# Zero matmuls ahead of the first direct product, a reordered direct block and a shorter last addition, in an eight-core transformer layer

### What is the reference?

```python
def reference(x, wq, wk, wv, wo, q_norm_w, k_norm_w, W_r, W_k, W_v, mu_r, mu_k):
    # x is (4, 4096, 1024); every weight has 1024 input columns; eps 1e-5 in the layer norm
    xn = _layernorm(x)
    # attention: 16 query heads, 4 key/value heads of 64, window of 16 tokens back, ALiBi bias
    q, k, v = xn @ wq.T, xn @ wk.T, xn @ wv.T
    q, k = _rmsnorm(q, q_norm_w), _rmsnorm(k, k_norm_w)
    attn = softmax(q k^T / 8 + bias, masked to rel in [-16, 0])
    a = (attn @ v) @ wo.T
    # channel mixing: each token is mixed with the token before it
    xr = mu_r * xn + (1 - mu_r) * xn_prev
    xk = mu_k * xn + (1 - mu_k) * xn_prev
    f = sigmoid(xr @ W_r) * (square(relu(xk @ W_k)) @ W_v)
    return x + a + f
```

### Which lines change?

Three things are changed. Six matmuls of 512 columns, `onesd` by the zeros in `pbuf[1]`, are put on PE between the statistics of the first half and the first direct step; they write `psC`, which is overwritten afterwards. The second half of the direct block has its steps (0, 0) and (1, 1) in other places, so that the quadrants end in the order 1, 0, 3 (steps counted 5, 6, 7) where they ended 0, 3, 1; the slots of the ring and the copies out of `psX` follow. In the very last block, DVE adds `U2` to the output of quadrant (0, 1) while PE still works, and then adds PE's last product straight to the output; POOL's addition and its semaphore are left out there, and the last store waits for DVE.

```diff
--- before.py
+++ after.py
@@ -49,14 +49,14 @@
 
 
 
-DIRECT = [(0, 0), (2, 0), (1, 1), (3, 1), (2, 0), (0, 0), (3, 1), (1, 1)]
+DIRECT = [(0, 0), (2, 0), (1, 1), (3, 1), (2, 0), (1, 1), (0, 0), (3, 1)]
 HW = HALO + TILE // 2
 
 
 def seg_done(o):
 
 
-    return {0: 5, 2: 7, 5: 6}.get(o, 0) if o < SEG else o + 1
+    return {0: 6, 2: 5, 5: 7}.get(o, 0) if o < SEG else o + 1
 
 
 def _mask(first):
@@ -242,6 +242,7 @@
         s_v, s_ksq, s_qsq, s_rrows = sem("s_v"), sem("s_ksq"), sem("s_qsq"), sem("s_rrows")
         s_exp, s_pt, s_o = sem("s_exp"), sem("s_pt"), sem("s_o")
         g_stage, g_x = sem("g_stage"), sem("g_x")
+        v_last = sem("v_last")
 
         def sync_program(SY):
             for i in range(8):
@@ -311,6 +312,8 @@
                 c = 4 * m + 2 * (j - J_O)
                 if (m, n) == (0, 0):
                     SY.wait_ge(v_c11, 4 * t + j - J_V + 1)
+                elif (t, j, m, n) == (NT - 1, J_O + 1, 0, 1):
+                    SY.wait_ge(v_last, 1)
                 else:
                     SY.wait_ge(g_stage, 3 * (4 * t + j - J_V) + {(1, 1): 1, (1, 0): 2, (0, 1): 3}[m, n])
                 SY.dma_start(out=yout3[:, c:c + 2, TILE * t + 256 * n:TILE * t + 256 * n + 256],
@@ -533,6 +536,9 @@
 
             for h, (mean, msq) in enumerate(((psX[:, 0:256], psX[:, 512:768]), (psB[:, 0:256], psC[:, 0:256]))):
                 if h == 1:
+
+                    for i in range(6):
+                        T.matmul(psC[:, 0:512], onesd[:, :], pbuf[1][:, :], start=True, stop=True)
                     direct(0)
                 T.wait_ge(v_fold, 2 * h + 1)
                 T.matmul(mean, onesd[:, :], XK3[:, 4, 256 * h:256 * h + 256], start=True, stop=True)
@@ -711,10 +717,10 @@
                 if bi == 0:
                     if s == 6:
                         V.wait_ge(t_seg, 6)
+                        V.tensor_copy(K3[:, :, HW:KW], psX[:, 0:512].rearrange("p (c t) -> p c t", c=2)).then_inc(v_c22, 1)
+                        V.wait_ge(t_seg, 7)
                         V.tensor_copy(VT3[:, 0, HW:KW], psX[:, 512:768]).then_inc(v_c21, 1)
                         V.tensor_copy(VT3[:, 1, HW:KW], psX[:, 768:1024]).then_inc(v_c12, 1)
-                        V.wait_ge(t_seg, 7)
-                        V.tensor_copy(K3[:, :, HW:KW], psX[:, 0:512].rearrange("p (c t) -> p c t", c=2)).then_inc(v_c22, 1)
                     return
                 if s in (0, 2) and not (s == 2 and staged):
                     return
@@ -739,9 +745,17 @@
                 elif s == 4:
                     V.tensor_tensor(C22V if staged else out_view(j, 1, 1), shaped(C22V), shaped(B3),
                                     op=ALU.add).then_inc(v_c22, 1)
+                    if bi == NB * NT - 1:
+
+                        dst = out_view(j, 0, 1)
+                        V.wait_ge(g_x, 8 * NT)
+                        V.tensor_tensor(dst, dst, U2V, op=ALU.add)
                 elif s == 5:
                     V.tensor_tensor(S1V if staged else out_view(j, 1, 0), shaped(S1V), shaped(C3),
                                     op=ALU.add).then_inc(v_c21, 1)
+                elif bi == NB * NT - 1:
+                    dst = out_view(j, 0, 1)
+                    V.tensor_tensor(dst, dst, B3, op=ALU.add).then_inc(v_last, 1)
                 else:
                     V.tensor_tensor(U2V if staged else out_view(j, 0, 1), shaped(U2V), shaped(B3),
                                     op=ALU.add).then_inc(v_c12, 1)
@@ -1117,6 +1131,8 @@
                                             op=ALU.add).then_inc(g_x, 1)
                     else:
                         for done, m, n, st in ((v_c22, 1, 1, C22V), (v_c21, 1, 0, S1V), (v_c12, 0, 1, U2V)):
+                            if bi == NB * NT - 1 and (m, n) == (0, 1):
+                                break
                             dst = out_view(j, m, n)
                             G.wait_ge(done, bi + 1)
                             G.tensor_tensor(dst, dst, st, op=ALU.add).then_inc(g_stage, 1)
```

### Where does the old version spend its time?

The page is one execution under the profiler, slowest core; times in us unless marked ns, Lnnn a source line. Parts: engine busy times, 40 slices in busy tenths (PEclk is TensorE's granted clock), DMA queues, the critical chain, the costliest instruction groups (busy, mean ns, idle before and its releaser), DMA issues.

```text
span 1210.1 us, 18556 instructions; the slowest of 8 cores (1196.7 to 1210.1 us)
## 1 busy us (share of the span) xinstructions
PE 1176.3 (97%) x6806; PEld 1000.9 (83%) x6806; DVE 637.3 (53%) x764; ACT 262.2 (22%) x365; POOL 133.1 (11%) x84
## 2 busy tenths in 40 slices
PE   4989989999999999999999999999999999999998
PEld 4878778887888888888888888888888888888887
DVE  5757567777851345565762154565565244534241
ACT  2012225320001224431001113542000112353100
POOL 0000000044220000003420000002422000000231
PEclk9999999999999999999999999999999999999999
DMA  6374784454774574454566476345466448446441
GB/s 178 126 258 130 179 250 160 149 210 147 229 240 157 151 247 139 122 193 139 169 180 242 140 209 191 123 129 199 143 192 185 137 135 257 141 128 202 141 139 53
DMA packets 73943, 206.85 MB, mean 171 GB/s; under 512 B 8960, under 2 KB 19712, under 8 KB 73856
## 3 DMA queue, kind: packets, MB, share of 16 engines
q1 hardware_dynamic: 72672, 205.61, 54.3%
q10 hardware_dynamic: 1184, 0.07, 0.1%
HBM read 172.09 MB, written 33.55 MB: 170 GB/s over the span
## 4 chain that ended last, share of the span: by engine, by line
PE 91%; DMA 4%; DVE 2%; SPq 1%; DVEq 1%; issue 1%; POOLq 0%; ACT 0%; ACTq 0%
PE psC L447 35%; PE psB L447 24%; PE psA L447 23%; PE psX L465 2%; PE psZ L487 2%; PE psY L475 2%; DMA rr<-p 1%; DMA rbuf<-rr 1%; PE psX L520 1%; PE psZ L493 1%; DVEq L860 1%; DMA xbuf<-xin 1%; SPq L306 1%; SPq L297 0%; DMA ring<-w_raw 0%
## 5 line engine op out<-in xcount | busy, mean ns | idle before, releaser
L447 PE MATMUL psC<-t,ring 128*128 128x256 f32 x2064 | 472.3, 382 | 9.6 <-DVE vtbuf L714 5.0
L447 PEld LDWEIGHTS psC<-t,ring 128*128 128x128 f32 x2064 | 391.5, 191 | 71.0 <-issue 18.6
L447 PE MATMUL psB<-t,ring 128*128 128x256 f32 x688 | 158.4, 384 | 0.0
L447 PEld LDWEIGHTS psB<-t,ring 128*128 128x128 f32 x688 | 130.6, 192 | 21.7 <-issue 4.0
L447 PE MATMUL psA<-xnbuf,ring 128*128 128x256 f32 x608 | 137.9, 380 | 0.0
L447 PEld LDWEIGHTS psA<-xnbuf,ring 128*128 128x128 f32 x608 | 114.6, 190 | 15.8 <-issue 0.7
L958 ACT COPY s1buf<-psA 128x512 f32<-128x512 f32 x43 | 25.2, 585 | 437.4 <-PE psA L447 348.2
L738 DVE TENSOR_TENSOR c22buf<-s1buf,psC 128x512 f32<-128x512 f32 x43 | 29.6, 688 | 143.6 <-PE psC L447 143.2
L1109 POOL TENSOR_TENSOR rbuf<-rbuf,xrbuf 128x512 f32<-128x512 f32 x8 | 10.1, 1266 | 861.0 <-DVE rbuf L731 861.0
L726 DVE TENSOR_TENSOR u2buf<-s1buf,psC 128x512 f32<-128x512 f32 x43 | 29.6, 688 | 133.8 <-PE psC L447 132.0
L447 PE MATMUL psB<-xnbuf,ring 128*128 128x256 f32 x304 | 68.7, 379 | 0.0
(11 more groups left out here) (183 smaller groups left out, 1230.2 us busy)
## 6 DMA issues: line engine op xcount, KB each, us to landing
ring<-w_raw SPq DMA_DIRECT2D x132, 512.0 KB, 4.2
ring<-w_sum SPq DMA_DIRECT2D x132, 512.0 KB, 4.0
w_sum<-ring SPq DMA_DIRECT2D x44, 512.0 KB, 4.4
rbuf<-rr SPq DMA_DIRECT2D x32, 256.0 KB, 6.9
xrbuf<-xin SPq DMA_DIRECT2D x16, 512.0 KB, 7.5
yout<-rbuf SPq DMA_DIRECT2D x32, 256.0 KB, 4.3
xbuf<-xin SPq DMA_DIRECT2D x6, 1024.0 KB, 9.0
aux<-w_raw SPq DMA_DIRECT2D x11, 512.0 KB, 6.2
```

What stands on the lines that cost most here:

```text
L447: mm = T.matmul(out, w[:, 256 * ch + 128 * co: 256 * ch + 128 * co + 128], mov[ch], start=(s in (0, 1, 4) and ch == 0 and co == 0), stop=( ...
```

### How fast was the old version?

| what | value |
|---|---|
| time, median of 3 runs | 1209.53 us (1207.62 to 1288.01) |
| time of the profiled execution | 1211.66 us |
| span of the profiled execution (slowest core, core 3) | 1210.1 us |
| spans of the eight cores | 1196.7 to 1210.1 us |
| PE matmuls busy | 1176.3 us, 97% of the span |
| DVE, ACT, POOL busy | 637.3, 262.2, 133.1 us |
| chain that ended last, by engine | PE 91%, DMA 4%, DVE 2% |

### What did the forecast say?

PE was taken to bound the kernel, busy 97% of the span. Gains of 5.0 + 1.75 + 0.3 + 1.4 = 8.45 us, less 1.5 us, gave 1202.5 us, between 1199 and 1207 in 8 cases of 10.

### What happened to the run time?

Faster: a run takes 0.84% less time than it did.

The changed kernel took 1198.7 us (median of 4 runs) where the kernel before took 1209.91 us beside it. The ratio is 0.9916, with a 95% interval of 0.9903 to 0.993: 10.2 us less, between 8.5 and 11.7 us. The profiled execution took 1200.98 us; its slowest core is core 5 (before it was core 3), with a span of 1199.4 us.

A forecast was written before the change was run, and what follows sets the result against it.

The forecast's parts named there:

- The rival: In the held-load run: copy order or earlier keys' quadrant is the cause; wait under 2 us, time within 2 us; no chance given.
- 5.0 us of waiting: After the direct block, before segment 8: PE's wait goes because the load is free at the fifth count; 5.0 us.
- 1.75 us of slow restart: Segment 8, after PE's wait: 5.38 us against segment 7's 3.62; this excess goes too, 1.75 us.
- The six matmuls of zeros: Before the first direct step: it runs at full speed, but nearly all 1.4 us becomes a wait; 0.3 us left.
- the way to be slower: Zeros outlast the 5.7 us gap, earlier loads collide with the next input, a late norm restarts PE slowly; near 1213 us.
- The last addition: At the kernel's end: POOL's addition of 1.26 us and hand-over of 0.14 us leave the chain; 1.4 us.
- the 1.5 us taken off for gains given back in tile 0: Tile 0: later waits for norms (3.9 us) and a weight sum (2.2 us) may take back gains; 1.5 us deducted.

### Why the prediction came out as it did

**The main cause of the 10.2 us is one load that leaves earlier.** The operand that DVE needs for the first weight sum of the next block is loaded into a ring slot that one of the eight direct steps at the start of the kernel reads. Before, this step was the last of eight, so the load left after the block, DVE idled for 7.00 us, and PE waited 5.00 us for DVE's copies (`vtbuf`) and then ran the next segment, segment 8, in 5.38 us instead of 3.62. With its step moved two places forward the load leaves while PE still works (49.66 us, in the profiled execution), and both losses are gone. The new order alone took the kernel from 1208.54 to 1201.23 us (6.8 us by the ratio); the complete change with only this load held back to its old place took 1208.0 us, where without the hold it takes 1198.7 us. The rival, that the order of the copies or the earlier end of the keys' quadrant did it, is ruled out by the latter, which kept both and still lost the gain.

**The size of this step was right.** The prediction gave it 5.0 us of waiting and 1.75 us of slow restart, 6.75 us. The mean of eight cores from PE's first statistics to the transposes behind segment 8 fell from 53.40 to 46.55 us with the new order alone, 6.85 us. Its parts were 4.5 us of waiting (start of segment 7 to start of segment 8, 8.10 to 3.63) and 2.3 us in segment 8 (5.93 to 3.64): on the mean core the wait was shorter and the restart longer than on the core that the prediction read. The prediction placed the load near 49 us and its landing near 54; in the profiled core of the changed kernel it was issued at 49.66 and DVE could start at 55.41, about 1 us later, with 0.87 us of idle time; 0.5 us of that is this core's later start (its statistics began at 17.07 us, those of the core that the prediction read at 16.53). It cost PE nothing on that core, because the copies still ended within segment 7; on two other cores of the changed kernel PE still waited 0.2 us for `vtbuf`.

**The slow restart came and went with PE's idle time.** With the load held back, the granted clock fell to 0.94 of full speed while PE was idle and to 0.78 in the 6.3 us after it, and was 1.00 again from 71.5 us; segment 8 took 5.13 us. In the changed kernel, with no wait there, the clock stayed at 1.00 and segment 8 took 3.62 us. The Trainium skill, "TensorE: Matmul & The Clock Gate", section "What's actually happening", puts it so: "the default state is throttled, and activity releases the throttle." By that, the trace agrees. But not every wait is followed by slow matmuls. A later weight sum in tile 0 made PE wait on the slowest core of either profile, the kernel before first:

```profile
146.34 5.38 PE L447 MATMUL psC<-t,ring 128*128 128x256 f32 x16 [2.24 <-DVE ring L619]
140.37 3.69 PE L450 MATMUL psC<-t,ring 128*128 128x256 f32 x16 [2.66 <-DVE ring L625]
```

The shorter wait was followed by the slow segment (granted clock 0.68 from 146.3 to 151.7 us), the longer one by a segment at nearly full rate (1.00). So a wait can cost twice, and the rows have to say whether it does.

**The six matmuls of zeros were predicted at 0.3 us on the slowest core and perhaps 1 us elsewhere; they gave 0.4 us on the mean core.** They raise the rate of the first direct step (5.28 to 6.93 us before on the eight cores, 3.83 to 3.91 after), but the statistics that follow wait for DVE's fold, and these came no sooner than 13.2 us after PE's first statistics on any core of any profile. Before, the cores needed 13.2 to 14.5 us there, 13.60 on the mean; with zeros all need 13.2. That is 0.4 us. On the core that the prediction read, the gain was nothing: there the statistics already waited 0.17 us for the fold, so that the 0.3 us had no row behind it. Elsewhere it was up to 1.3 us. The kernel with zeros alone took 1208.2 us against 1208.54, ratio 1.0003 (0.9992 to 1.0014).

**Of the way to be slower, one part came true and cost nothing.** The prediction feared that the zeros last longer than the gap of 5.7 us. They do: 5.95 us to 7.16 us on the eight cores, so that the first direct step began up to 1.1 us later than its input allowed. It still ended 0.5 to 1.6 us before the fold. Of the feared slow restarts after a late norm, none shows on the slowest core of the changed kernel: after that wait (1.41 us) the next segment took 3.72 us.

**The last addition was predicted at 1.4 us, and the tail shrank by 1.4 to 1.5 us**, from 4.82 to 3.32 us with this part alone and to 3.34 us with all. The timing of this part alone says 2.5 us (1.3 to 3.7), which holds the 1.4, and the mean span of the cores became 1.4 us shorter.

**The step that failed is the 1.5 us taken off for gains given back in tile 0.** The prediction argued that the waits for the query norms (3.9 us) and a weight sum (2.2 us) hang on transfers that a faster start does not shorten. But from the transposes behind segment 8 to the last matmul the eight cores took 1128.07 us on the mean before and 1128.04 us after (1127.52 to 1128.86 in four other kernels, made of parts of the change): nothing was given back. The rows show the step that was wrong: these transfers are issued by the same chain of work, and so left earlier with it. On the slowest core of the profile before and of the one after, the last weight load ahead of the sum, the sum itself and the load of the norms stand at

```profile
129.44 0.67 SPq L274 DMA_DIRECT2D ring<-w_raw  x1
141.45 1.23 DVE L616 TENSOR_TENSOR ring<-aux,ring 128x1024 f32<-128x1024 f32 x1 [6.91 <-DMA ring<-w_raw]
143.48 2.52 SPq L306 DMA_DIRECT2D rbuf<-rr  x4
```

and

```profile
123.63 0.34 SPq L275 DMA_DIRECT2D ring<-w_raw  x1
135.47 1.23 DVE L622 TENSOR_TENSOR ring<-aux,ring 128x1024 f32<-128x1024 f32 x1 [7.33 <-DMA ring<-w_raw]
136.10 2.52 SPq L307 DMA_DIRECT2D rbuf<-rr  x4
```

They are 5.8, 6.0 and 7.4 us earlier, where the transposes were 6.4 us earlier (69.56 and 63.17 us); PE's two waits were 2.2 and 3.9 us before, 2.7 and 1.4 us after. Without the deduction the sum was 8.45 us; the traces show 7.2 + 1.5 = 8.7 us, and the timed 10.2 us (8.5 to 11.7) holds it. The predicted 1202.5 us was therefore too high: the median of the changed kernel, 1198.7 us, lies just below the stated low end of 1199, and the ratio 0.9916 of the 1209.53 us from which the prediction started gives 1199.4, just above it.

**What stays open** is the 1.5 us between 8.7 and 10.2 us. The mean span of the eight cores over the executions fell from 1201.02 to 1192.37 us, which is 8.7 us again; so the average core gained no more than the traces show. The time is that of the slowest core, and there two things differ. The cores that start later than their neighbour, of which the slowest is one, had lost more before: 4.8 to 5.4 us in the wait for `vtbuf` where the others lost 3.7 to 4.0, and from start to transposes they gained 7.6 us on the mean where the others gained 6.8. And in the profile before, the slowest core ran two more segments of tile 0 slowly, in 5.38 and 5.41 us, which that of the changed kernel ran in 3.69 and 3.72. This second part scatters: from the transposes to the last matmul the slowest core took 1135.8 us before, 1133.0 after, and 1131.7 to 1134.7 in the four other kernels. No run separates it.

### What carries over to other kernels?

Where a ring slot is refilled after its last reader, order the readers by who needs the refill first: look for an idle engine whose releaser is a transfer, go back to the wait that let the transfer be issued, and move that reader forward. A wait of PE should be priced with the slow matmuls after it, where the rows show some; a matmul that is sped up in front of another wait should be priced at what that wait leaves. When a start gets faster, do not deduct for later waits on transfers that the same chain issues, unless the profile shows that they would not start earlier with it. And where the time is that of the slowest of eight cores, read the late cores beside the early ones: here the same wait was about 1 us longer on the late ones.

### What did the runs show of the hardware that was not expected?

**The clock column shows nothing of the slow start.** In the kernel before, PE's first direct step on core 3 shows the rate in the counts of these windows (stretch and its length, then busy us and instructions of PE, PEld, DVE, ACT and POOL, the granted clock, the DMA share, GB/s):

```profile
24.30:27.00 2.70, 2.70 (x6) 2.12 (x7) 2.61 (x4) 0.00 (x0) 0.00 (x0) 1.00 0.01 5
27.00:29.60 2.60, 2.58 (x11) 1.74 (x10) 2.38 (x6) 0.00 (x0) 0.00 (x0) 1.00 0.01 3
```

Six records in 2.70 us are 0.45 us each, eleven in 2.60 us are 0.24 us: about a factor of two, as between the levels of 1.2 and 2.4 GHz, while the granted clock reads 1.00 in both. With the zeros ahead of it the whole step ran at the higher rate (3.83 to 3.91 us). That the low rate was the lower clock level is a reading of these rates; no row shows it. The second restart, at 64 us, does show in that column (0.70 from 64.3 to 70 us). The Trainium skill, "TensorE: Matmul & The Clock Gate", section "Seeing it yourself", warns that these clock events have been seen to be unreliable in traces; by that, the trace agrees, and durations are the better witness at the start of a kernel.

**In each pair of cores one is late, and only the late one waits longer afterwards.** In all six profiles (the two kernels and four others made of parts of the change) and each of the pairs 0 and 1, 2 and 3, 4 and 5, 6 and 7, one core began its statistics 0.9 to 3.9 us after the other. PE's waits between the transposes behind segment 8 and 340 us were 2.3 us on the early core, in 24 pairs of 24, and 3.5 to 9.5 us on the late one; the slowest core of the kernel was a late one each time. The Trainium skill, "Trainium Architecture — The Big Picture", section "The hierarchy (trn2)", has these same pairs share one HBM stack. Whether that sharing is the reason was not tested.

**An addition on DVE slowed one on POOL.** With DVE's early addition beside it (0.68 us, two operands in SBUF), POOL's took 1.58 to 1.59 us on all eight cores, both in the changed kernel and in the one with the new last addition alone. On the eight cores of the kernel before, which lacks DVE's early addition, it took 1.26 to 1.27 us. The Trainium skill, "SBUF — State Buffer", section "Who interferes with whom", says that a DVE instruction with two SBUF inputs contends with a GpSimd instruction that reads SBUF. The trace agrees: on core 5 of the changed kernel DVE had 0.46 us left when POOL's began, and POOL's lasted 0.32 us longer.
